# The shared expert's first groups in three fp32r products, split by ScalarE and GpSimd

### What does this kernel compute?

```python
xn2 = _ln(x, ln2_g, ln2_b)
xt = xn2.reshape(b * s, d)                       # 8192 tokens x 128
probs = softmax(xt @ gate_w)
gate_val, expert_idx = max(probs), argmax(probs)
...                                              # moe_out: the chosen expert's gelu layer, times gate_val
rm = gelu(xt @ rW1 + rb1) @ rW2 + rb2            # the shared expert, FFN = 512
coef = softmax(xt @ coef_w + coef_b)
ff = moe_out * coef[:, 0:1] + rm * coef[:, 1:2]
return x + ff
```

### Which lines change?

The split of `rw1` and of groups 1 to 3 into an upper part (a copy to fp32r) and a lower part (the difference) is made at the start of the stage: the upper parts by ScalarE, ahead of the exponentials, the lower parts by GpSimd, ahead of its scatters. Group 3's upper part is made behind the GELUs of group 1, since it takes the buffer of group 1. All groups but group 0 then have the three fp32r products.

```diff
         def _(pool):
+            pool.wait_ge(a_h, 1)
+            pool.tensor_tensor(rw1l[:], rw1[:], rw1h[:].bitcast(F32), ALU.subtract).then_inc(p_s, 1)
+            for g in range(1, IB):
+                pool.wait_ge(a_h, g + 1)
+                if g == 3:
+                    pool.wait_ge(f_l1, 2 * FC)
+                pool.tensor_tensor(xgl[:, g % 2], xg[:, g], xgh[:, g % 2].bitcast(F32),
+                                   ALU.subtract).then_inc(p_s, 1)
             pool.wait_ge(d_idx, 1)
...
         def _(act):
...
+            def upper_rows(g):
+
+                act.wait_ge(s_xg[g], 16)
+                nc.scalar.copy(xgh[:, g % 2], xg[:, g]).then_inc(a_h, 1)
+            nc.scalar.copy(rw1h[:], rw1[:]).then_inc(a_h, 1)
+            upper_rows(1)
+            upper_rows(2)
             act.wait_ge(r_e, 1)
             nc.scalar.activation(ex[:]..., ACT.Exp)
...
-            groups(act, shared, 1, NG - 1, 2, NG)
+            shared(1, 1)
+            act.wait_ge(p_s, 2)
+            upper_rows(3)
+            groups(act, shared, 2, NG - 1, 2, NG)
...
         def _(dve):
...
             shared(0, 0)
-            nc.vector.tensor_copy(rw1h[:], rw1[:]).then_inc(f_h, 1)
-            dve.wait_ge(f_h, 1)
-            nc.vector.tensor_tensor(rw1l[:], rw1[:], rw1h[:].bitcast(F32), ALU.subtract).then_inc(f_s, 1)
             split(IB, 0)
             shared(1, 1)
...
         def _(pe):
...
-                    exact = isinstance(g, int) and g < IB
-                    if not exact:
-                        wait(pe, f_s, g - 2)
+                    if isinstance(g, int) and g < IB:
+                        pe.wait_ge(p_s, g + 1)
+                    else:
+                        wait(pe, f_s, g - 3)
                     for j in chunks:
                         wait(pe, f_ge, FC * (g - 1) + j + 1, FC * NG)
-                        for n, (w, x) in enumerate(((rw1, xg[:, buf]),) if exact else
-                                                   ((rw1h, xgh[:, par]), (rw1h, xgl[:, par]), (rw1l, xgh[:, par]))):
+                        for n, (w, x) in enumerate(((rw1h, xgh[:, par]), (rw1h, xgl[:, par]), (rw1l, xgh[:, par]))):
                             last = nc.tensor.matmul(hbank[j], w[:, j * P:(j + 1) * P], x,
-                                                    start=(n == 0), stop=(exact or n == 2))
+                                                    start=(n == 0), stop=(n == 2))
                         last.then_inc(f_l1, 1)
```

More of the change, by code:

```diff
@@ L1122, in experts @@
     s_acc = [sem(f"s_acc{i}") for i in range(YB)]
+    a_h, p_s = sem("a_h"), sem("p_s")
     f_r, f_x3, f_a, f_h, f_s = (sem("f_" + n) for n in "r x3 a h s".split())
@@ L1288, in split @@
                 nc.vector.tensor_copy(xgh[:, par], xg[:, buf]).then_inc(f_h, 1)
-                wait(dve, f_h, g - 2, NG)
+                wait(dve, f_h, g - 3, NG)
                 nc.vector.tensor_tensor(xgl[:, par], xg[:, buf], xgh[:, par].bitcast(F32),
```

### What did one profiled run look like?

How to read it: one execution, slowest core, us unless ns; L and a number is a source line. 1 busy time by engine, 2 the same in 40 slices (tenths; PEclk the granted TensorE clock), 3 DMA queues, 4 the chain that set the end, 5 groups by cost and what they waited for, 6 DMA issues and landing times. The chain is left out here.

```text
span 663.4 us, 20006 instructions
## 1 busy us (share of the span) xinstructions
PE 582.2 (88%) x6820; PEld 461.7 (70%) x6822; DVE 437.8 (66%) x1422; ACT 362.0 (55%) x827; POOL 333.9 (50%) x371
## 2 busy tenths in 40 slices
PE   3773789889899889899889978999999999999994
PEld 2553655556565566565566656689998999999993
DVE  5874455867667776667776545765564777777772
ACT  1550276666766656766666743543443456655662
POOL 7440651434334434344433011277775488888885
PEclk9996899999999999999999998999999999999997
DMA  7760552022022221122211033976653355555543
GB/s 197 223 182 6 142 142 66 18 81 60 24 82 80 79 79 43 37 80 79 79 40 40 1 97 99 349 217 181 178 163 108 81 71 66 75 68 68 72 59 29
DMA packets 95649, 63.69 MB, mean 96 GB/s; under 512 B 7267, under 2 KB 86836, under 8 KB 95348
## 3 DMA queue, kind: packets, MB, share of 16 engines
q1 hardware_dynamic: 80756, 49.17, 26.9%
q0 software_dynamic: 12464, 9.19, 9.9%
q10 hardware_dynamic: 2384, 4.74, 1.9%
HBM read 36.23 MB, written 26.85 MB: 95 GB/s over the span
## 5 line engine op out<-in xcount | busy, mean ns | idle before, releaser
L1184 POOL DMA_INDIRECT out<-ysb,number x71 | 113.4, 1597 | 34.1 <-issue 21.3
L1218 ACT ACTIVATE hT<-pair,w1b 128x128 f32<-128x128 f32 x284 | 81.2, 368 | 61.1 <-PE pair L1473 61.1
L723 ACT ACTIVATE pt<-pair 128x1024 f32<-128x1024 f32 x64 | 65.7, 1026 | 61.4 <-PE pair L923 61.3
L775 DVE TENSOR_REDUCE nmx<-spair 128x16 bf16<-128x1024 f32 x64 | 78.2, 1221 | 10.4 <-PE spair L895 8.3
L1178 POOL DMA_INDIRECT xs_dram<-xh,slot x64 | 64.3, 1004 | 37.5 <-issue 19.2
L659 POOL TENSOR_TENSOR veb<-mvb,eps 128x4 f32<-128x4 f32 x16 | 3.2, 200 | 144.6 <-DVE mvb L850 144.6
L1459 PE MATMUL bank<-w,hT 128*128 x568 | 75.3, 276 | 0.6 <-DVE yb L1364 0.4
L1473 PE MATMUL pair<-xsT,w1b 128*128 128x128 f32 x568 | 75.0, 275 | 0.0
L911 PE MATMUL pair<-qm,km 64*128 64x256 f32 x512 | 72.6, 402 | 0.0
L1459 PEld LDWEIGHTS bank<-w,hT 128*128 128x128 f32 x568 | 69.1, 192 | 1.2 <-issue 1.2
L1473 PEld LDWEIGHTS pair<-xsT,w1b 128*128 128x128 f32 x568 | 69.1, 192 | 0.0
(11 more groups left out here) (217 smaller groups left out, 1190.2 us busy)
## 6 DMA issues: line engine op xcount, KB each, us to landing
xin<-in_x SPq DMA_DIRECT2D x32, 256.0 KB, 3.6
xs_dram<-blank SPq DMA_DIRECT2D x18, 260.0 KB, 3.9
xsl<-xs_dram SPq DMA_DIRECT2D x36, 130.0 KB, 2.3
cin<-in_ctx SPq DMA_DIRECT2D x16, 256.0 KB, 3.4
x_dram<-x SPq DMA_DIRECT2D x16, 256.0 KB, 2.3
xt_dram<-x2nT SPq DMA_DIRECT2D x16, 256.0 KB, 2.1
xg<-xt_dram SPq DMA_DIRECT2D x16, 256.0 KB, 3.3
x2g<-x_dram SPq DMA_DIRECT2D x16, 256.0 KB, 3.7
```

What stands on the lines that cost most here:

```text
L723: nc.scalar.activation(pt[:, q].rearrange("p r b c -> p (r b c)"), pair[:].rearrange("p r c -> p (r c)"), ACT.Exp).then_inc(e_exp, 1)
L775: nc.vector.tensor_reduce(nmx[:, t % 2, :, 0:8], spair[:].rearrange("p r (n k) -> p r n k", k=L), AX.X, ALU.max, negate=True).then_inc(d_m ...
L1184: pool.indirect_dma_start(out, bass.IndirectOffsetOnAxis(ap=number[:, v % YB:v % YB + 1], axis=0), ysb[:, v % YB], None, compute_op=ALU.ad ...
L1218: last = nc.scalar.activation(hT[:, k, j], pair[:, k, j * P:(j + 1) * P], ACT.Gelu, bias=w1b[:, 2 * par + k, FF + j:FF + j + 1])
```

### How fast was the old version?

| what | value |
|---|---|
| time, median of 3 runs (lowest to highest) | 665.54 us (665.24 to 670.87) |
| profiled execution: its own time; span of its core | 665.33 us; 663.4 us |
| busy: PE, DVE, ACT, POOL | 582.2, 437.8, 362.0, 333.9 us |
| chain that ended last: POOL; issue; PE | 27%; 6%; 2% of the span |
| POOL scatter to `xs_dram` (line 1178) | x64, 64.3 us busy, mean 1004 ns |
| POOL add into `out` (line 1184) | x71, 113.4 us busy, mean 1597 ns |
| POOL subtraction or sum of 128x512 float32 (line 637) | mean 1271 ns |
| DVE split of `rw1` (lines 1316, 1318), at 430.42 us | 0.42 and 0.69 us |
| ACT: `w1` and `w2` DMA issues end; the two exponentials end | 414.73 us; 416.89 us |
| DVE first reads those exponentials (line 1255) | 419.62 us |
| ACT GELU of 128x512 float32 (line 1206) | mean 688 ns |

### Faster or slower?

The edit cost 1.2% of the run time.

The changed kernel took 677.22 us (median of 4 executions, 671.6 to 678.18) against 667.63 us for the kernel before (665.24 to 670.87): 1.0122 times, with a 95% interval of 1.0062 to 1.0181. This ratio counts two more executions of the changed kernel (674.4 and 677.31 us), so it is not the quotient of the two medians, which is 1.0144. The kernel is slower by 8 to 10 us. The profiled execution took 671.6 us, 6.3 us more than the profiled one of before.

What follows compares the result with a forecast made beforehand. GpSimd's scatters were taken to bound the kernel from 426.8 us on; TensorE's savings end in a wait, so 665.5 + 0 us. It predicted 665.6 us, range 664.2 to 669.0 us.

Steps and rivals of the forecast that it cites:

- GpSimd bounds the kernel from 426.8 us on: From 426.8 us to the end: 64 scatters start once slot is written; the load behind the last ends TensorE's wait.
- Three fp32r products for a chunk take 0.68 us against 0.86 us: TensorE's first layer, three groups: twelve chunks save about 2.1 us, but standstill grows from 0.79 to about 2.9 us.
- What could move is the start of the scatters: Ahead of GpSimd's first scatter: ScalarE's copies and GpSimd's subtractions could delay it, but both were claimed to fit; 0 us.
- The sum of the path is 665.5 + 0 us: Whole kernel: the change adds nothing to the 665.5 us path, as the transpose still starts near 514 us.
- ScalarE's copies push the two exponentials to 419.0 us: Before the scatters: three copies of about 0.7 us precede the exponentials, which VectorE first reads at 419.6 us; just fits.
- GpSimd's last subtraction ends 1.1 us before slot is ready: Before the scatters: four subtractions of about 1.3 us each fit in 18.26 us of idle time, ending near 425.4 us.
- The strongest way to slower: Ahead of the expert stage: longer standstill lowers TensorE's clock; last group's second layer takes 2.9 us more, kernel about 668.5 us.

### Why was the prediction wrong?

It forecast 665.6 us, no change, with a range up to 669.0 us, and gave 5% to slower by over 1%. The kernel took 677.22 us against 667.63 us by the medians, and 1.0122 times as long by the ratio over all executions.

The main cause: TensorE's new wait for the split parts stands ahead of the loop over the first layer's chunks, and the first call of the stage has no chunks. That call is only there for the second layer of group 0, in front of the expert counts. The changed kernel's TensorE stood still there for 7.52 us where it had been 0.71 us, and as the counts lead to the ranks, to each token's slot and to GpSimd's first scatter, and the scatters bound the rest, the stretch from the stage's start to the counts grew from 6.77 to 13.61 us: 6.84 us, against a growth of the whole span of 6.4 us. With the wait left out of the call without chunks the ratio fell from 1.0122 to 1.0047. With the splits kept but plain float32 products in groups 1 to 3, as before the change, it was 1.0157 (1.0102 to 1.0213) with the wait in place and 1.0009 (0.997 to 1.0047) with it left out of that call. So the wait costs the time, with or without the new products; whether the products add up to 0.4% is open.

Step by step:

- *GpSimd bounds the kernel from 426.8 us on, and the transpose at the head of the routed expert waits for its last scatter.* Right. From the first scatter to the first add into the output it took 96.21 us (before 96.24 us), and from there to the end 140.35 us (before 140.39 us).
- *Three fp32r products for a chunk take 0.68 us against 0.86 us, and the 2.1 us saved end in front of a wait, as a standstill of about 2.9 us.* Right: the standstill ahead of the routed expert was 3.10 us, and the saving was worth nothing.
- *What could move is the start of the scatters.* The right place, and here the step failed: "The sum of the path is 665.5 + 0 us". Three terms that lead to it were priced, ScalarE's copies, GpSimd's subtractions and VectorE's chain, and each against its own slack. TensorE's part in the routing chain was taken as unmoved, without going through the order of its calls. The diff shows the wait at the head of the function, the calls of TensorE's program begin with `shared(1, 1, range(0))` and `counts()`, and the prediction's own times put the split of group 1 near 418.0 us (a copy of 0.7 us from 414.7 us on, then two subtractions of 1.3 us each), some 7 us behind the stage's start. The missing term is 7.52 - 0.71 = 6.81 us.
- *ScalarE's copies push the two exponentials to 419.0 us, just ahead of VectorE's first read at 419.6 us.* The size was right: they ended 7.4 to 7.6 us into the stage in every variant with the copies, where 7.9 us had been forecast. The margin was not safe, because it was read from an execution whose counts began 6.77 us into the stage. With the wait left out of the empty call VectorE waited 0.22 us where the counts began at 5.49 us, 0.30 us where they began at 5.28 us (with added matmuls further on), and not at all where they began at 6.86 us (with plain products).
- *GpSimd's last subtraction ends 1.1 us before slot is ready, and so is free.* It did end in time (431.44 us, slot written at 432.95 us), but it was not free: VectorE's multiply of two SBUF tiles, begun 0.82 us after it, took 1.02 us instead of 0.69 us. With the wait left out of the empty call it took 1.13 us, and with plain products as well 1.60 us (from 428.82 us, beside a subtraction from 428.61 to 429.88 us). In all six profiles with this subtraction the multiply ended 0.54 or 0.55 us behind its end, wherever it had begun, as if most of it had stood still until then. This agrees with the Trainium skill, "SBUF — State Buffer", section "SBUF: two separate sides": VectorE and GpSimd share a pair of ports under an exclusive lock, which a VectorE operation with two SBUF inputs needs against a GpSimd operation that reads SBUF, and whoever starts later waits. Why 0.54 us were left and not the whole 0.69 us is not shown. The operation right before, which reads one operand from PSUM, stayed at 0.69 us beside the same subtraction.
- *The strongest way to slower: the longer standstill ahead of the routed expert lets TensorE's granted clock fall, and the last group's second layer (32 matmuls) takes 2.9 us more.* It is real but was not the cause. In both profiles of the changed kernel the clock stayed at 1.00 through that standstill. With the wait left out of the empty call it fell to 0.50, the lower level, behind 3.26 us of standstill, and the 32 matmuls took 5.09 us instead of 3.74 us, 1.35 us more; the first add then came 97.92 us behind the first scatter, 1.7 us more than before.

Still open is the remaining 0.47% with the wait left out of the empty call (3.1 us): 0.8 us from counts to scatter and up to 1.7 us of lower clock are in its trace, but the same with plain float32 products, at 1.0009 (0.997 to 1.0047), also had a fall of the clock, and added matmuls that were to keep TensorE busy ahead of the routed expert ran past the end of the standstill and came out at 1.0041. Open also is why four executions of the changed kernel took about 677 us, one 674.4 us and the two profiled ones 671.6 and 673.6 us; no profile shows one of the four. The three profiles of variants in which the stage began late (415.0 to 418.4 us, against 410.0 to 412.0 us in the five others) have the granted clock at 0.50 for 13 to 14 us from between 397 and 402 us on, ahead of every changed instruction; one of them, with the wait in place and plain products, was such a long execution, 678.09 us. The kernel before ranged from 662.9 to 671.2 us over its executions, which would fit the same; neither of its two profiles shows it.

### What carries over to other kernels?

A wait that a helper puts at its head is met by every call of the helper, those with nothing to wait for too: for a new wait, list the calls in the engine's order and ask of the first one what stands behind it. When work is moved to idle engines, the sum needs the time at which the last of their results is there and the first instruction that asks for it, on every engine, not only that the idle time is long enough. And put a wait on the instruction that reads the data, not on the block that holds it.

### What did the runs show of the hardware?

GpSimd's subtraction of 128x512 into fp32r took 1.26 to 1.30 us; VectorE's multiply of two SBUF tiles (0.69 us alone) ended 0.54 or 0.55 us behind its end in six profiles, wherever it had begun, and so took 1.02 to 1.61 us, while VectorE's sum with an operand in PSUM kept 0.69 us.

TensorE's clock did not do the same thing in every execution: behind 3.10 and 3.19 us of standstill it stayed at 1.00, behind 3.26 us it went to 0.50, and in the two kernels with plain products it stayed at 1.00 behind 1.92 us and went to 0.50 behind 1.98 us. The same two float32 chunks of group 0's first layer (four rows), which no variant touches, took 1.88 us in the profile of the kernel before, at 1.00, and 3.47 us in that of the changed kernel without the wait in the empty call, at 0.50 for the most part. The Trainium skill, "TensorE: Matmul & The Clock Gate", section "What's actually happening", says of a kernel's start that the number of matmuls run at the lower clock differs from run to run; the differences here lie in the middle of the kernel.
